# Inverse softmax sums issued by SyncE, local attention a slot earlier, value products in the first body, and a reordered prologue

**Trace summary.** How to read it: one execution, slowest core, us unless ns; L and a number is a source line. 1 busy time by engine, 2 the same in 40 slices (tenths; PEclk the granted TensorE clock), 3 DMA queues, 4 the chain that set the end, 5 groups by cost and what they waited for, 6 DMA issues and landing times.

```text
span 297.8 us, 8591 instructions
## 1 busy us (share of the span) xinstructions
PE 248.9 (84%) x3234; PEld 185.9 (62%) x3234; DVE 200.9 (67%) x693; ACT 147.1 (49%) x357; POOL 59.8 (20%) x113
## 2 busy tenths in 40 slices
PE   1898593989999799589979959989687597999885
PEld 1764373667876578367657727847587456575884
DVE  1968937947948975883996687586912435757855
ACT  0546213465553568065267724824400268575673
POOL 2302400410406520040662004250000620001000
PEclk9999888799999799999999979999959689999999
DMA  7967966696872669637357173656610000000001
GB/s 222 338 245 186 289 232 153 149 228 221 208 196 73 164 143 285 156 94 170 88 142 178 36 185 84 158 126 148 128 37 2 0 0 0 2 3 0 1 2 35
DMA packets 33567, 38.01 MB, mean 128 GB/s; under 512 B 4728, under 2 KB 19584, under 8 KB 33536
## 3 DMA queue, kind: packets, MB, share of 16 engines
q1 hardware_dynamic: 20704, 32.09, 40.7%
q10 hardware_dynamic: 12832, 5.51, 7.9%
HBM read 32.87 MB, written 4.72 MB: 126 GB/s over the span
## 4 chain that ended last, share of the span: by engine, by line
PE 63%; DVE 15%; ACT 7%; DMA 6%; issue 5%; POOL 2%; POOLq 0%; DVEq 0%; SPq 0%; ACTq 0%
PE pO L808 18%; PE pS L794 15%; PE pM L849 5%; PE pO L774 4%; PE pS L980 3%; DMA rinv_dram<-RT 3%; PE pO L980 2%; DVE PT L1154 2%; DVE SM L1137 2%; DMA RS<-rinv_dram 2%; PE pO L1002 2%; DMA VEC<-vec_dram 2%; PE pO L783 1%; PE pM L774 1%; PE pO L742 1%
## 5 line engine op out<-in xcount | busy, mean ns | idle before, releaser
L794 PE MATMUL pS<-cnT,QK 128*128 128x512 f32 x128 | 66.7, 646 | 6.9 <-DVE mrow L1137 5.7
L808 PEld LDWEIGHTS pO<-PT,NCB 32*128 32x128 f32 x2048 | 62.8, 198 | 6.1 <-issue 5.8
L808 PE MATMUL pO<-PT,NCB 32*128 32x128 f32 x2048 | 65.8, 285 | 0.0
L1137 DVE CUSTOM_DVE_ANT_0 SM<-pS,MB 128x512 f32<-128x512 f32 x64 | 43.2, 689 | 22.2 <-PE pS L794 21.4
L544 ACT ACTIVATE SM<-SM,negm 128x512 f32<-128x512 f32 x64 | 45.2, 708 | 0.0
L1154 DVE STREAM_TRANSPOSE PT<-SM 128x512 f32<-128x512 f32 x64 | 40.4, 683 | 5.2 <-ACT SM L544 5.2
L794 PEld LDWEIGHTS pS<-cnT,QK 128*128 128x128 f32 x128 | 23.1, 202 | 30.5 <-issue 20.8
L553 ACT ACTIVATE NC<-CTX,cnm,crs 128x128 f32 (+1 forms) x48 | 19.7, 482 | 6.1 <-POOL cnm L435 6.1
L542 ACT ACTIVATE pn<-snm 128x4 f32<-128x4 f32 x16 | 3.3, 206 | 37.8 <-DMA rinv_dram<-RT 30.4
L1172 DVE TENSOR_TENSOR AC<-pO,RS 128x512 f32<-128x512 f32 x16 | 10.9, 681 | 14.9 <-PE pO L808 11.3
L118 POOL TENSOR_SCALAR cn_v<-cmv 128x8 f32<-128x8 f32 x7 | 1.8, 253 | 86.1 <-DVE cmv L1103 86.1
(11 more groups left out here) (215 smaller groups left out, 412.8 us busy)
## 6 DMA issues: line engine op xcount, KB each, us to landing
NCB<-bands_dram SPq DMA_DIRECT2D x64, 256.0 KB, 4.7
bands_dram<-NC SPq DMA_DIRECT2D x16, 256.0 KB, 5.5
RS<-rinv_dram ACTq DMA_DIRECT2D x16, 256.0 KB, 5.4
CTX<-ctx_in_dram SPq DMA_DIRECT2D x3, 1024.0 KB, 8.4
CTX<-ctx_in_dram SPq DMA_DIRECT2D x2, 512.0 KB, 7.5
MK<-mask_dram SPq DMA_DIRECT2D x4, 256.0 KB, 8.4
CTX<-w_dram SPq DMA_DIRECT2D x4, 256.0 KB, 5.5
WqT<-wqT_dram ACTq DMA_DIRECT2D x1, 512.0 KB, 4.9
```

Of the source, the lines that this page charges most:

```text
L794: pe.matmul(pS[q % 2][:, :], QK[:, k, 4 * q:4 * q + 4, :].rearrange("p h i -> p (h i)"), cnT[:, k % 2, :], start=True, stop=True).then_inc ...
L808: ins = pe.matmul(pO[:, a, 0:P], NCB[N * a:N * a + N, k % 2, pb, t, :], PT[N * a:N * a + N, k % 2, :, m:m + N], start=(pb == 0 and t == 0) ...
L1137: dve.tensor_tensor_reduce(SM[:, k % 2, q, :], pS[q % 2][:, :], MB[:, k % 2, :], 1.0, -BIG, ALU.add, ALU.max, mrow[:, k, q:q + 1]).then_in ...
```

**Timings so far.**

| what | value |
|---|---|
| median of three runs | 299.1 us |
| profiled execution, its own time | 299.65 us |
| profiled execution, span of the trace | 297.8 us |
| TensorE busy | 248.9 us (84%) |
| VectorE busy | 200.9 us (67%) |
| ScalarE busy | 147.1 us (49%) |
| GpSimd busy | 59.8 us (20%) |
| granted TensorE clock, mean | 0.948 |

**Task.**

```python
x = x + _L0_xattn_ref(_layernorm(x), ctx_1024, mask, ...)   # heads: softmax(q k^T) v, then @ Wo, then layernorm
x = x + _L0_attn_ref(_layernorm(x), ...)                    # windows of 64 (32 rows and 32 of padding), 16 heads of 8
x = x + _L0_ffn_ref(_layernorm(x), ...)                     # top 2 of 8 experts, swiglu
```

**Change tried.** SyncE, instead of ScalarE, issues the store and the reload of the inverse sums, in one list with the stores and reloads of the normalised context and all big loads; context and masks of groups 2 and 3 and the experts are issued inside the slots. The first context load is split by batch. The roots of the prologue move from VectorE's iteration to GpSimd's power. The value products and their copies move from the prologue into slots 0 and 1 of the first body, the null value to slots 2 and 3. The prologue's matrix order changes, with three products on a zeroed tile ahead and an early exponential on ScalarE. Normalisation of batches 2 and 3 moves from VectorE and GpSimd's later order to ScalarE. Exponential and probabilities of local attention move from slot 2 to slot 1, its second moments ahead of two masked maxima in slot 0.

```diff
@@ sync
+            def keep_rinv(b):
+                sp.wait_ge(rinv_ready, b + 1)
+                if b >= 2:
+                    sp.wait_ge(rs_landed[b % 2], 16 * (b // 2))
+                sp.dma_start(rinv_dram[b % 2], RT[:, N * (b % GB):N * (b % GB) + N]).then_inc(rinv_kept, 16)
+            def load_rs(b):
+                sp.wait_ge(rinv_kept, 16 * b + 16)
+                if b >= 2:
+                    sp.wait_ge(ac_copied, b - 1)
+                sp.dma_start(RS[:, b % 2, :]...).then_inc(rs_landed[b % 2], 16)
...
             for b in range(2):
                 keep_ctx(b)
                 load_bands(b)
+            sp.dma_start(Wv[:, :, :], ...).then_inc(ld_wv, 16)
+            keep_ctx(2)
+            keep_rinv(0)
+            load_ctx(GB, 2 * GB, ld_ctx[1])
+            load_rs(0)
             load_mask(1)
-            for g in range(2, G):
-                load_ctx(GB * g, GB * (g + 1), ld_ctx[g])
-                load_mask(g)
...
+            for b in range(B - 1):
+                keep_rinv(b + 1)
+                if b + 2 < B:
+                    load_bands(b + 2)
                 if b + 3 < B:
                     keep_ctx(b + 3)
+                load_rs(b + 1)
...
+                if b == 1 or b == 2:
+                    load_ctx(GB * (b + 1), GB * (b + 2), ld_ctx[b + 1])
+                    load_mask(b + 1)
+                if b == 3:
+                    sp.wait_ge(vb_copied, 1)
+                if 3 <= b < 3 + E:
+                    load_expert(b - 3)
@@ scalar
-            def keep_rinv(b, k):
-            def load_rs(b, k):
...
             copy_cT(1, 1, pO[:, 0, :], True)
-            act.wait_ge(wB_ready, 1)
-            copy_heads(Bm, pM, 0, wB_copied, VEC[:, V_LNCS:V_LNCS + 1])
+            ctx_apply(0, 2)
             exps(0, 0)
-            act.wait_ge(wB_ready, 2)
-            copy_heads(Bm, pM, 1, wB_copied, VEC[:, V_LNCS:V_LNCS + 1])
             copy_cT(2, 2, pO[:, 0, :])
-            keep_rinv(0, 0)
-            load_rs(0, 0)
+            ctx_apply(0, 3)
@@ scalar, body
-                    if k == 2 and not first:
-                        local_exp(it - 1)
+                    if k == 0 and first:
+                        copy_values(0)
+                    if k == 1 and first:
+                        copy_values(1)
-                    if onward:
-                        keep_rinv(b + 1, (k + 1) % GB)
...
-                        copy_qk(it + 1)
-                    if onward:
-                        load_rs(b + 1, (k + 1) % GB)
+                        copy_qk(it + 1, quartets=range(0, 1))
+                    if k == 1 and not first:
+                        local_exp(it - 1)
+                    if k == 1 and not last:
+                        copy_qk(it + 1, quartets=range(1, HG))
@@ tensor
+            pe.wait_ge(warm, 1)
+            for _ in range(3):
+                pe.matmul(pM[1][:, :], PT[:, 0, 0, 0:P], PT[:, 0, 0, :], start=True, stop=True)
...
-            value_products(0)
+            scores(0, 0, 0, range(2, HG))
             scores(1, 1, 0)
-            value_products(1)
             ctx_T(2, 2, pO[:, 0, :])
@@ tensor, body
                     if k == 0 and first:
+                        pe.wait_ge(cT_copied, GB)
+                        value_products(0)
+                    if k == 1 and first:
+                        value_products(1)
+                    if k == 2 and first:
                         null_value()
+                    if k == 3 and first:
+                        pe.wait_ge(cT_copied, b + 3)
+                        null_value_out()
@@ vector
-            inv_sqrt(dve, link, (nt_v, nt_a), crs[:, 0:2 * T], cmv[:, 0:2 * T, 1], 1e-6, 2 * T, True)
+            first_moments_of(0)
+            first_moments_of(1)
             first_norm(0)
+            first_norm(1)
+            dve.wait_ge(ld_ctx[0], 16)
+            ctx_moments(0, 2).then_inc(moments_ready, 1)
...
-            mask_max(1, 1)
-            shift(1, 1)
-            dve.wait_ge(inv_ready, 1)
-            first_norm(2)
+            mask_max(1, 1, range(0, 2))
             probs_T(0, 0)
             sums(0, 0)
+            mask_max(1, 1, range(2, HG))
+            shift(1, 1)
@@ vector, body
+                    if k == 0 and not first:
+                        local_norm2(it - 1)
                     if k == 1 and not first:
                         local_v(it - 1)
                     if ahead:
                         mask_max(b + 2, (k + 2) % GB, range(2, HG))
                         shift(b + 2, (k + 2) % GB)
-                    if k == 0 and not first:
-                        local_norm2(it - 1)
...
                     if k == 1 and not first:
                         local_max(it - 1)
-                    if k == 2 and not first:
                         local_probs(it - 1)
@@ gpsimd, prologue
+            pool.wait_ge(x_moments, 1)
+            pool_rsqrt(pool, link, cn_v, minus_half, xrs[:, 0:G], xmv[:, 0:G, 1], 1e-5 * 1e-6, G, 1 + 1e-6).then_inc(x_inv, 1)
+            for b in range(2):
...
+                pool.wait_ge(first_moments, b + 1)
+                pool_rsqrt(pool, link, cn_v, minus_half, crs[:, c], cmv[:, c, 1], 1e-6, T).then_inc(first_inv, 1)
```

More of the change, by code:

```diff
@@ L112, in inv_sqrt, with pool_rsqrt @@
             link(eng.tensor_tensor(out, out, a, ALU.mult))
-def pool_rsqrt(pool, link, tmp, minus_half, out, var, eps, n):
-    link(pool.tensor_scalar(tmp[:, 0:n], var, eps, None, ALU.add))
+def pool_rsqrt(pool, link, tmp, minus_half, out, var, eps, n, gain=1.0):
+    if gain == 1.0:
+        link(pool.tensor_scalar(tmp[:, 0:n], var, eps, None, ALU.add))
+    else:
+        link(pool.tensor_scalar(tmp[:, 0:n], var, gain, eps, ALU.mult, ALU.add))
     return pool.tensor_tensor(out, tmp[:, 0:n], minus_half[:, 0:n], ALU.pow)
@@ L364, in _ @@
                 load_bands(b)
-            load_mask(1)
-            for g in range(2, G):
-                load_ctx(GB * g, GB * (g + 1), ld_ctx[g])
-                load_mask(g)
[L369 to L385, removed]
+            sp.dma_start(Wv[:, :, :], wv.rearrange("c (k p) -> c k p", p=P)).then_inc(ld_wv, 16)
+            keep_ctx(2)
+            keep_rinv(0)
+            load_ctx(GB, 2 * GB, ld_ctx[1])
+            load_rs(0)
+            load_mask(1)
+            for b in range(B - 1):
+                keep_rinv(b + 1)
+                if b + 2 < B:
+                    load_bands(b + 2)
                 if b + 3 < B:
                     keep_ctx(b + 3)
[L388 to L391, removed]
+                load_rs(b + 1)
+                if b == 0:
+                    sp.dma_start(ROWS[:, :, :], rows.broadcast_to([P, 3, C])).then_inc(ld_rows, 16)
+                    sp.dma_start(Wqkv[:, :], wqkv).then_inc(ld_loc, 16)
+                    sp.dma_start(Wout[:, :], wout).then_inc(ld_loc, 16)
+                    sp.dma_start(Gate[:, :], gate).then_inc(ld_loc, 16)
+                    sp.dma_start(B2[:, :], b2).then_inc(ld_loc, 16)
+                if b == 1 or b == 2:
[5 more added lines that the diff above has]
+                    load_expert(b - 3)
             most = G - 1
@@ L464, in ffn_inv @@
                            n).then_inc(ffn_inv_ready, 1)
+            pool.wait_ge(x_moments, 1)
+            pool_rsqrt(pool, link, cn_v, minus_half, xrs[:, 0:G], xmv[:, 0:G, 1], 1e-5 * 1e-6, G, 1 + 1e-6).then_inc(x_inv, 1)
+            for b in range(2):
+                c = slice(b * T, (b + 1) * T)
+                if b == 0:
+                    pool.wait_ge(x_inv, 1)
+                else:
+                    pool.wait_ge(first_inv, b)
+                pool.wait_ge(first_moments, b + 1)
+                pool_rsqrt(pool, link, cn_v, minus_half, crs[:, c], cmv[:, c, 1], 1e-6, T).then_inc(first_inv, 1)
             pool.wait_ge(ld_mask[0], 16)
@@ L468, in _ @@
             mask_bias(1, 1)
+            pool.wait_ge(first_inv, 2)
             ctx_inv(2, 1)
-            def wait_masks():
-                for g in range(1, G):
-                    pool.wait_ge(ld_mask[g], 16)
             def body(it, first=False, last=False):
@@ L490, in _ @@
             body(0, first=True)
+            for g in range(2, G):
+                pool.wait_ge(ld_mask[g], 16)
             pool.wait_ge(ld_rows, 16)
@@ L613, in _, with copy_values @@
             copy_cT(1, 1, pO[:, 0, :], True)
-            act.wait_ge(wB_ready, 1)
-            copy_heads(Bm, pM, 0, wB_copied, VEC[:, V_LNCS:V_LNCS + 1])
+            ctx_apply(0, 2)
             exps(0, 0)
-            act.wait_ge(wB_ready, 2)
-            copy_heads(Bm, pM, 1, wB_copied, VEC[:, V_LNCS:V_LNCS + 1])
             copy_cT(2, 2, pO[:, 0, :])
-            keep_rinv(0, 0)
-            load_rs(0, 0)
+            ctx_apply(0, 3)
+            def copy_values(half):
+                act.wait_ge(wB_ready, half + 1)
+                copy_heads(Bm, pM, half, wB_copied, VEC[:, V_LNCS:V_LNCS + 1])
             def body(it, first=False, last=False):
@@ L654, in body @@
```

(80 more changed lines are left out.)

89 lines of the change are left out of this document (36 added, 53 removed).

**After the run.** The kernel now needs 4.3% less time.

The kernel takes 287.35 us (median of four runs) against 299.23 us of the kernel before on the same chip: the ratio is 0.957 with a 95% interval of 0.950 to 0.964, a gain of 11.9 us by the medians. The profiled execution took 286.53 us, its span is 284.7 us.

The account below looks back on a forecast made before the run. TensorE was taken to bound the kernel's middle only where nothing delays its products of probabilities and values; where the change acts, latencies set the pace. 5.7 + 7 + 4.5 = 17.2, so 299.1 - 17.2 = 281.9: 282 us, between 271 and 293.

Parts of the forecast that it names:

- Ahead of the first product of probabilities and values: Stretch up to that product at 39.56 us: root replaced, value products and a normalisation leave it, together about 5.7 us gained.
- Two value products: Before the first product of probabilities and values: two blocks of value products, 1.16 us each, leave that stretch.
- the root: Before the first product: GpSimd's power replaces VectorE's iterated root (14.82 to 17.05 us), for about 1 us less.
- The normalisation: Before the first product: a normalisation of 2.42 us on VectorE leaves that stretch.
- The first body: Chain of waits with a 7.46 us store and 5.16 us reload of inverse sums; 7 of 12.6 us gained.
- ScalarE's standing: In the first body: ScalarE stands still for the inverse sums' store; with SyncE issuing, its exponentials no longer wait.
- The three later rounds: TensorE waits 9.9 us there for local probabilities; coming a slot earlier saves half, VectorE gives some back: 4.5 us kept.
- The end: The stretch after the loop, claimed to be unchanged.
- The strongest way to a slower time: SyncE's ordered list holds inverse sums behind other waits; 1.3 us in all 16 batches, 21 us, some 303 us; slower: 0.07.

**Why the prediction was right, and which of its terms were off.**

The forecast was 282 us, 271 to 293, with 0.87 for faster; the kernel took 287.35 us against 299.23 us, ratio 0.957 (0.950 to 0.964). Direction and range held. The gain is 11.9 us by the medians and 12.9 by the ratio, where 17.2 had been summed.

**The main cause.** The measured gain hangs on one part of the change: the moments of batches 2 and 3 are taken ahead of the first masked maxima, their normalisation is done by ScalarE, and VectorE is free for the first probabilities. With this part alone taken back the kernel took 297.57 us, ratio 0.989, so 9.4 of the 12.9 us were lost again. Done alone on the kernel before, it made 294.56 us out of 299.0, ratio 0.986, 4.2 us, so the rest of its worth needs the other parts. The second cause is smaller and less sure: with SyncE's issuing of the inverse sums alone taken back the kernel took 289.14 us, and the ratio rose from 0.957 to 0.968, 3.4 us, with intervals that touch.

**Ahead of the first product of probabilities and values: 5.7 us forecast, 6.7 measured (39.6 to 32.9 us).** That the sum came near is luck, for its parts did not. Two value products (2.3 us in the sum) were put back and moved the start by 0.5 us; the root, about 1 us by estimate, moved it by 1.0 us when VectorE's iteration was put back. Kernels with one and the same prologue differ by 1.5 us there, so neither worth is shown. The normalisation, counted at its 2.42 us of VectorE, is the term that was too small: put back, the first product started at 39.1 us, 6.2 later. Alone on the kernel before it moved the start by 2.2 us (39.6 to 37.4), all the other parts without it by 0.5: the sum added up pieces of which 4.0 us come only together. It also missed that the moments lie on the same path (1.56 and 0.6 us in the chain with the part taken back), and the clock: the scores of batch 2, the last ahead of the product, took 3.63 us before and 3.78 us with the part taken back, there at a granted clock of 0.50 after waits of 2.64 and 2.80 us, and 1.95 us in the kernel after at 1.00. The Trainium skill ("TensorE: Matmul & The Clock Gate", section "What's actually happening") says that the gate sets the clock by how busy the engine has been, with the lower one as its default; the trace agrees with the 0.50 after the waits.

**The first body (the first group of four batches, up to its output projection): 7 us forecast, 0.8 measured. This is the term that was mis-sized.** Up to the second product the size came nearly as forecast: ScalarE's 16.8 us of standing for stores went to none, and the step from the first product to the second fell from 15.6 to 9.7 us, 5.9 of the 7. Of these, 2.6 are the shorter store and reload of the first batch's inverse sums (12.0 us before, 9.4 after), 1.5 that the store begins earlier against the first product (3.0 us ahead of it, 1.5 before), and 1.8 come after the reload, where the scores ahead of the second product take 1.96 us at a granted clock of 1.00 instead of 3.75 us at 0.50. ScalarE's standing, the reason that the forecast gave, was not the last thing waited for there: VectorE stood 1.9 us longer for the reload. With ScalarE issuing again the step was 14.1 us, but then the context of the next group, 1 MB, also went out ahead of the first store, and 4.1 of the 4.3 us are longer transfers, so whether the issuer or the order of the loads makes it is open. But the sum stopped at the second product. From the third product to the projection TensorE works without waiting, and there time is lost again: the kernel before took 15.2 us, after 19.4, with the null value (1.68 us) moved in from an idle stretch and a pause of 1.67 us inside a product. The step between, from the second product to the third, grew by 0.9 us, with a value product of 1.12 us in it. The stage varies (43.1 to 50.1 us in three kernels in which it is the same, 44.8 before), but even the shortest of these gains less than 2 us and not 7. With the normalisation part alone, value products and null value at their old places, it took 41.0 us.

**The three later rounds: 4.5 us forecast, 5.6 measured.** The waits for the local probabilities went, as forecast, but the gain fell unevenly: 4.6 us in the second loop round, 1.2 in the last, none in the first. With local attention put back the second loop round took 53.2 us (50.4 before, 45.8 after), so there the slot is worth more than was counted, while the last round stayed at 38.0 us and the first took 49.0 against 51.4. In the first loop round TensorE now pauses 2.19 and 3.95 us inside unbroken rows of matmuls, and without these 6.1 us the round would be 45.2 us, like the second one's 45.8. With local attention put back, and TensorE waiting 2.16 and 3.30 us for other engines ahead of the two places, both pauses are missing. The pauses of the kernel after end when instructions have arrived, as the last section shows; with the experts loaded later they shrank to one of 1.86 us and the round to 47.1 us, but the total stayed at 287.94 us.

**The end was said to be unchanged:** 72.5 us in both traces.

**The strongest way to a slower time** was that SyncE's single list would hold each batch's inverse sums back. Little of it came true: VectorE waits 11.1 us in all for the reloads, in 3 of 16 batches; 7.1 of them belong to the last batch, whose product itself ended only 0.6 us before the scaling began.

**What to carry to other kernels.**

When idle time is taken out of a stretch, follow the chain to the next point where the busiest engine works without gaps: work moved in beyond that point costs its full length. Look in each engine's order for work of a later item that stands in front of the item on the path; moving it to another engine here was worth more than the 2.42 us in its row once the rest of the path was short (6.2 us at the first product), because of what waited behind it and the lower clock after the waits. Undo each part alone before giving it its share, and do it alone as well: here one part was worth 4.2 us alone and 9.4 with the others. And see how far a stage moves between kernels that leave it as it is (1.5 us ahead of the first product here) before reading a difference there.

**What the runs showed of the hardware that was not expected.**

TensorE pauses inside rows of matmuls that wait for no semaphore, when its list is gone through for the first time, and the pauses end when instructions have come. The chain of waits of the kernel after in the first loop round:

```profile
97.09 2.19 issue
99.28 1.45 PE pS L824 x3
...
119.84 0.33 PE pM L928 x24
120.17 3.95 issue
124.11 0.27 PE pM L928 x5
```

The second of these pauses, after 24 of 32 matmuls of the local products, was 3.95 us after, 3.05 with the inverse sums on ScalarE, 1.86 with the experts loaded later, and missing with local attention put back; in the kernel before 0.86 us stood after 30 of the 32. No such pause shows in the second loop round. The two loop rounds of the kernel after, in windows (columns as above):

```profile
76.97:128.32 51.35, 44.55 (x709) 32.90 (x709) 36.33 (x119) 26.93 (x70) 14.57 (x26) 0.97 0.67 168
128.32:174.10 45.78, 42.87 (x710) 32.12 (x710) 36.72 (x124) 27.21 (x71) 14.56 (x26) 1.00 0.59 153
```

The work is the same, and 5.6 us more pass in the first. The traces also record the transfers that bring instructions. On the page of the kernel after (queue, kind: packets, MB, share of 16 engines):

```profile
q8 instruction: 20, 0.33, 0.5%
```

These are 20 packets of 16 KB, of 0.9 to 1.4 us each. Three of them landed at 70.13, 97.89 and 122.63 us, and the three pauses of this kernel ended at 71.67, 99.28 and 124.11, that is 1.54, 1.39 and 1.48 us later. Over the nine traces there are 19 such pauses of more than 0.55 us, and each ends 1.27 to 1.60 us after a packet of this queue has landed. After the packet of 127.67 us none started before 182.56, and nearly the whole second loop round (128.3 to 174.1 us) lies between. So, as far as times can show it, the pauses are TensorE waiting for instructions. After 17 of the 20 packets of the kernel after there is no such pause. A wait for another engine can take a pause's place: where TensorE stood 3.3 us for the local probabilities (three kernels), the pause at the local products was 0.86 us or missing. That bulk loads make the packets late is shown less well: 1.86 us with the experts loaded later, against 2.95 to 3.95 in the five kernels that load them early and have the new slot. The Trainium skill ("Runtime: NRT & Kernel Launch", section "Instruction fetch mechanics") says that the sequencer fetches pages of instructions by its own DMA queue, at a cost that is mostly hidden. The trace agrees on the queue and on "mostly", and differs by up to 3.95 us at the places where it is not hidden.
